# Multiplying the two convolution matrices first, and projecting once instead of twice

## The chip, the cores and the metric

The kernel runs on one core of a Trainium2 chip. The metric is the device time of one execution in microseconds (us), as the median of several runs. The core has five engines with instruction streams of their own: PE (TensorE, matmuls, with PEld for its weight loads), DVE (VectorE), ACT (ScalarE), POOL (GpSimd) and SP (SyncE), and 16 DMA engines. Streams wait for each other through semaphores.

## The reference, cut to what matters

Four layers work on 6250 nodes of 256 features: attention over edges, a mixture of experts with two experts per token, two graph convolutions in a row, and a second mixture. The change touches the two convolutions and what leads to them.

```python
def _gcn_conv(x, edge_index, W, b, num_nodes):
    ...                                     # self-loops added, dis = rsqrt(in-degree)
    norm = dis[src] * dis[dst]
    h = x @ W
    msg = h[src] * norm[:, None]
    out = jax.ops.segment_sum(msg, dst, num_segments=num_nodes)
    return out + b

z = _gcn_conv(x, edge_index, W1, b1, n)     # W1, W2: 256 x 256, b1, b2: 256
z = _gcn_conv(z, edge_index, W2, b2, n)
z = jnp.where(z >= 0, z, prelu_a[None, :] * z)

x = x + _L0_ffn_ref(_layernorm(x)[None], ...)[0]
x = x + _L1_gnn_ref(_layernorm(x), edge_index, ...)
```

With A for the sum over edges and S for the scaling by `dis`, a convolution is S A S x W + b. Between the two convolutions of this layer stands no nonlinear function.

## The kernel before

The nodes lie in SBUF as TL = 50 tiles of 128 rows (one row per partition) by 256 features, in f32. The program is a sequence of stages; each is a block in which every engine gets its own instruction stream, and each ends with a barrier of all engines. The stages around the change, in order:

1. `combine_and_project` ("cp" in the names). SP loads the kept nodes in two parts (`load_kept`), the first matrix W1 into `w`, and the edge list `m.records`. GpSimd gathers the expert result rows, 100 gathers in groups of 5 tiles. VectorE works in five groups of ten tiles: it adds the gathered rows, weighted, to the nodes (20 multiply-adds), takes the rows' statistics (ScalarE gives the square root), normalizes, and feeds pairs of tiles to the projection. The projected and scaled rows go to `m.acc` and, by SP, to the DRAM table `m.table1`.
2. `convolution` ("conv1"): 880 steps. In each GpSimd gathers 128 rows of the table by edge, VectorE writes a one-hot matrix, PE multiplies the two, and VectorE adds the result to a node tile in `m.acc`. There are 22 buffers for gathered rows.
3. `project_again` ("pa"): SP loads W2 and the bias. Per pair of tiles VectorE makes the rows z = dis * acc + b1, the projection multiplies by W2, VectorE scales by `dis` and writes `m.acc`, and SP stores the pair to `m.table2`.
4. `convolution` ("conv2") on `m.table2`, and then `second_mixture_route`.

The class `Project` is the projection of 25 pairs of tiles. Per pair, PE transposes the four 128x128 quarters into PSUM (`turn`, line 433), ScalarE copies them to SBUF (`copy`, line 461), PE multiplies them by `w` (`product`, line 443; four f32 products, shown as eight instructions), and VectorE takes the result (`scaled_post`, line 1743). It has two buffers of each kind, and the order on PE is written out: the transposes of pair i+1 stand ahead of the products of pair i. `store_pairs` (line 505) is SP's loop: it waits until a pair is done, and issues its store of 256 KB.

Names in the trace: `all_big` is one large SBUF tile from which most of the stages' memory is cut (`acc`, `w`, `row`, `rowT`, gathered rows), `second_x` the nodes, `table` the DRAM tables, `in_gw` and `in_gb` the convolutions' matrices and biases.

Of the kernel before, what the change touches and what calls it, by code (L numbers as in the profile page):

```python
# [22 lines left out]
ALU = mybir.AluOpType  # L23
ACT = mybir.ActivationFunctionType
AX = mybir.AxisListType

P = 128
N = 6250
D = 256
# [1140 lines left out]
def combine_memory(cx, topk):  # L1170
    c = cx
    c.rows = [cx.sb(f"crow{s}", [P, topk, CT, D]) for s in range(2)]
    c.s_pass = cx.sem("cpass")
    c.s_in = [cx.sem(f"cin{s}") for s in range(2)]
    c.s_used = [cx.sem(f"cused{s}") for s in range(2)]
    return c
# [61 lines left out]
def row_of(ap):  # L1238

    return ap.rearrange("(a n) -> a n", a=1).to_broadcast([P, ap.shape[0]])  # L1240
# [397 lines left out]
def combine_and_project(nc, m, a):  # L1638


    with ExitStack() as stack:
        cx = Ctx(nc, stack, "cp", Arena(m.big, m.free, BIG))
        stats_memory(cx, GT)
        c = combine_memory(cx, 2)
        w = cx.sb("w", [P, DC, D])
        project = Project(nc, cx, D, m.ident, w)
        s_w, s_list, s_store = cx.sem("w"), cx.sem("list"), cx.sem("store")
        s_first, s_rest = cx.sem("x_first"), cx.sem("x_rest")
        s_var, s_sd, s_ch = cx.sem("var"), cx.sem("sd"), cx.sem("ch")
# [2 lines left out]
        def groups(engine, group):  # L1652

            group(0, 0)
            with engine.Fori(0, (TL // GT - 1) // 2) as i:
                for j in range(2):
                    group(i * 2 + (j + 1), (1 + j) * GP % 2)

        @block.sync
        def _(sp):  # L1660
            load_kept(sp, m, s_first, s_rest)
            sp.dma_start(w[:], a["gw1"].rearrange("(c p) o -> p c o", p=P)).then_inc(s_w, 16)
            sp.dma_start(m.records[:], m.list_b.rearrange("(p c) t -> p c t", p=P)).then_inc(s_list, 16)
            store_pairs(sp, m.table1, lambda i: m.acc[:, bass.ds(i * (2 * D), 2 * D)].rearrange("p (t d) -> p t d", d=D),
                        project.s_post, s_store)
            sp.wait_ge(s_list, 16)
# [4 lines left out]

        @block.tensor
        def _(pe):
            pe.wait_ge(s_w, 16)
            project.tensor(pe)

        @block.scalar
        def _(act):
            def group(g, q):
                act.wait_ge(s_var, g + 1)  # L1680
                nc.scalar.activation(cx.sd[:], cx.var[:], ACT.Sqrt).then_inc(s_sd, 1)
                for k in range(GP):
                    project.copy(act, g * GP + k, (q + k) % 2)

            groups(act, group)

        @block.vector
# [50 lines left out]
def scaled_post(nc, m, project):  # L1738
    def post(pair, p):

        for j in range(2):
            t = pair * 2 + j
            ins = nc.vector.tensor_scalar(m.acc[:, bass.ds(t * D, D)], project.ps_h[p][:, j, :], m.dis[:, bass.ds(t, 1)],
                                          None, ALU.mult)
        return ins
    return post


def project_again(nc, m, a):

    with ExitStack() as stack:
        cx = Ctx(nc, stack, "pa", Arena(m.big, m.free, BIG))
        w = cx.sb("w", [P, DC, D])
        bias = cx.sb("bias", [P, D])
        project = Project(nc, cx, D, m.ident, w)
        s_w, s_store, s_ch = cx.sem("w"), cx.sem("store"), cx.sem("ch")
        block = stack.enter_context(nc.Block())

        @block.sync
        def _(sp):  # L1760
            sp.dma_start(w[:], a["gw2"].rearrange("(c p) o -> p c o", p=P)).then_inc(s_w, 16)
            sp.dma_start(bias[:], row_of(a["gb1"])).then_inc(s_w, 16)
            store_pairs(sp, m.table2, lambda i: m.acc[:, bass.ds(i * (2 * D), 2 * D)].rearrange("p (t d) -> p t d", d=D),
                        project.s_post, s_store)

        @block.tensor
        def _(pe):
            pe.wait_ge(s_w, 32)
            project.tensor(pe)

        @block.scalar
        def _(act):
            project.scalar(act)

        @block.vector
        def _(dve):
            v = nc.vector
            ch = Chain(dve, s_ch)
            dve.wait_ge(s_w, 32)

            def make(pair, p):
                for j in range(2):
                    t = pair * 2 + j
                    ins = v.scalar_tensor_tensor(project.row[p][:, j, :], m.acc[:, bass.ds(t * D, D)],
                                                 m.dis[:, bass.ds(t, 1)], bias[:], ALU.mult, ALU.add)
                return ins

            project.vector(dve, ch, make, scaled_post(nc, m, project), 0)


def second_mixture_route(nc, m, a, experts_w):
# [174 lines left out]
def program(nc, a):  # L1966
    with ExitStack() as stack:
# [46 lines left out]

            experts(nc, m, "ea", first, MT0, ACT.Gelu, m.out0, scatter_second)
        with ExitStack() as held:
            m.x = Ctx(nc, held, "second").sb("x", [P, TL * D])
            share(m, CUT_B)
            combine_and_project(nc, m, a)
            convolution(nc, m, "conv1", m.table1)  # L2020
            project_again(nc, m, a)
            convolution(nc, m, "conv2", m.table2)
            second_mixture_route(nc, m, a, second)
        experts(nc, m, "eb", second, MT1, ACT.Relu, m.out1, None)
# [79 lines left out]
```

## Time and profile before

| | us |
|---|---|
| median of 3 runs | 6694.47 (6690.37 to 6696.04) |
| profiled execution | 6697.78 |
| its span in the trace | 6696.1 |
| `combine_and_project` | about 3410 to 3582 |
| first convolution | about 3582 to 4700 |
| `project_again` | about 4701 to 4768 |
| second convolution | about 4768 to 5885 |

| engine | busy us (share of the span) |
|---|---|
| PE | 4954.8 (74%) |
| DVE | 3428.6 (51%) |
| ACT | 1568.6 (23%) |
| POOL | 4251.5 (63%) |

The shares are means over stages with different limits, so they don't tell what one stage waits for. The clock column in the windows (PEclk) is the TensorE clock that was granted, as a share of 2.4 GHz; its two levels are 1.2 and 2.4 GHz, 0.50 and 1.00. An entry such as [0.43 <-PE pa_ps_h L443] behind an instruction is the idle time of its engine ahead of it, and what ended it.

### The profile page before, as it was taken

The page shows a single profiled execution, that of the slowest core. Times are in us where ns is not written, and L with a number is a line of the kernel's source. Part 1 is how long each engine was busy: PE and PEld are TensorE (multiplying, and loading weights), DVE is VectorE, ACT ScalarE, POOL GpSimd, SP SyncE. Part 2 cuts the span into 40 slices and gives each one's busy share as a digit, 9 for nine tenths or more (in the row PEclk, how much of TensorE's full clock was granted, in tenths as well). Part 3 has the DMA queues.
Part 4 walks back from the last instruction along what each step waited for, and adds up shares of the span by engine and source line. Part 5 has one row for each costly group of instructions (what it writes and reads, how often), then busy time and mean ns, then how long its engine had stood idle before and what let it go on. Part 6 is the DMA issues. An engine that isn't in the chain of part 4 may idle for free. (4 is left out here: it accounts for less than half of the span.)

```text
span 6696.1 us, 110169 instructions
## 1 busy us (share of the span) xinstructions
PE 4954.8 (74%) x22818; PEld 3366.2 (50%) x22819; DVE 3428.6 (51%) x10700; ACT 1568.6 (23%) x3647; POOL 4251.5 (63%) x4380
## 2 busy tenths in 40 slices
PE   5688977777777433999946887777787887733992
PEld 3453336666666333999943333333433333323992
DVE  7687666666666661111145555554555555463115
ACT  0005654444444212555510000000000000001551
POOL 5777627777777556777765777777377777702003
PEclk7768989999999756999976666666766666655996
DMA  4100014444444632111133333334333333442113
GB/s 148 37 1 1 1 43 107 106 106 106 105 106 105 87 111 97 37 37 37 37 130 105 104 105 105 105 105 100 100 105 105 105 105 105 101 127 79 36 36 124
DMA packets 309052, 569.16 MB, mean 85 GB/s; under 512 B 99544, under 2 KB 204338, under 8 KB 307520
## 3 DMA queue, kind: packets, MB, share of 16 engines
q0 software_dynamic: 189424, 409.56, 24.3%
q1 hardware_dynamic: 96048, 136.12, 6.0%
q10 hardware_dynamic: 23328, 21.24, 0.9%
q14 instruction: 230, 1.88, 0.1%
q8 instruction: 22, 0.36, 0.0%
HBM read 469.64 MB, written 96.96 MB: 85 GB/s over the span
## 5 line engine op out<-in xcount | busy, mean ns | idle before, releaser
L519 POOL DMA_INDIRECT all_big<-table,all_big x2784 | 2676.5, 961 | 1121.6 <-issue 845.7
L747 PE MATMUL conv_ps_o<-all_big 128*128 128x256 f32 x3520 | 1774.0, 615 | 468.0 <-DMA all_big<-table,all_big 219.9
L747 PEld LDWEIGHTS conv_ps_o<-all_big 128*128 128x128 f32 x3520 | 794.5, 277 | 1446.9 <-DVE all_big L758 1128.1
L767 DVE TENSOR_TENSOR all_big<-all_big,conv_ps_o 128x256 f32 x1760 | 741.4, 421 | 1090.4 <-PE conv_ps_o L747 977.1
L193 POOL DMA_INDIRECT list_b<-first_place_b x831 | 811.7, 977 | 304.9 <-issue 261.7
L193 POOL DMA_INDIRECT list_a<-all_big x449 | 453.9, 1011 | 185.6 <-issue 140.7
L589 PE MATMUL att_ps_o<-all_big 128*128 128x256 f32 x2048 | 528.7, 405 | 35.6 <-DVE all_denom L643 34.3
L758 DVE TENSOR_SCALAR all_big<-all_lane_row,all_big 128x128 f32<-128x128 f32 x1760 | 526.7, 299 | 14.3 <-issue 14.2
L1189 POOL DMA_INDIRECT all_big<-results,all_out_gather x150 | 161.3, 1075 | 523.8 <-PEq L1890 437.9
L603 PE MATMUL att_ps_a<-all_ident_h,all_big 128*128 128x128 bf16 x1024 | 232.2, 227 | 291.7 <-DMA all_big<-table,all_big 262.2
L589 PEld LDWEIGHTS att_ps_o<-all_big 128*128 128x128 f32 x2048 | 399.7, 206 | 88.5 <-DVE all_denom L643 36.6
L1052 PE MATMUL ea_ps_h<-ea_xT,ea_own 128*128 128x128 f32 x3392 | 398.9, 276 | 0.0
L605 PE MATMUL att_ps_a<-all_ident,all_big 128*128 128x128 f32 x2048 | 398.1, 318 | 0.0
L1052 PEld LDWEIGHTS ea_ps_h<-ea_xT,ea_own 128*128 128x128 f32 x3392 | 390.2, 193 | 0.1
L1363 PE MATMUL pre_moved<-all_big 128*128 128x512 f16 x1528 | 362.3, 379 | 36.6 <-ACT all_big L1387 36.6
L1061 PE MATMUL ea_ps_y<-all_big,ea_hT 128*128 x1696 | 383.4, 379 | 0.0
L605 PEld LDWEIGHTS att_ps_a<-all_ident,all_big 128*128 128x128 f32 x2048 | 332.2, 204 | 13.7
L1151 DVE TENSOR_TENSOR ea_y<-ea_ps_y,ea_b 128x256 f32<-128x256 f32 x106 | 45.0, 425 | 567.3 <-PE ea_ps_y L1061 567.3
L1061 PEld LDWEIGHTS ea_ps_y<-all_big,ea_hT 128*128 128x128 f32 x1696 | 314.2, 190 | 38.4
L1105 ACT ACTIVATE ea_hT<-ea_ps_h,ea_b 128x128 f32<-128x128 f32 x848 | 241.5, 368 | 336.9 <-PE ea_ps_h L1052 329.1
L1387 ACT ACTIVATE all_big<-all_big,pre_value 128x128 f16<-128x128 f16 x764 | 264.8, 394 | 132.4 <-PE pre_moved L1363 96.8
L461 ACT ACTIVATE all_big<-pa_ps_t 128x512 f32<-128x512 f32 x25 | 14.9, 597 | 1170.5 <-PE pa_ps_t L433 1170.5
(301 smaller groups left out, 6352.3 us busy)
## 6 DMA issues: line engine op xcount, KB each, us to landing
all_big<-table,all_big POOLq DMA_INDIRECT x2784, 2.8
slots<-all_big SPq DMA_DIRECT2D x1, 13568.0 KB
ea_x<-slots SPq DMA_DIRECT2D x106, 128.0 KB
results<-ea_y ACTq DMA_DIRECT2D x106, 128.0 KB
list_b<-first_place_b POOLq DMA_INDIRECT x831, 2.2
table<-all_big SPq DMA_DIRECT2D x50, 256.0 KB
all_big<-in_e0w SPq DMA_DIRECT2D x1, 8192.0 KB
all_big<-in_e0w SPq DMA_DIRECT2D x2, 4096.0 KB, 16.9
```

The source lines that it names most:

```text
L193: pool.indirect_dma_start(out=records, out_offset=bass.IndirectOffsetOnAxis(ap=place[0:lanes, c, 0:1], axis=0), in_=place[0:lanes, c, 1:3] ...
L519: pool.indirect_dma_start(out=rows[s][:, j, :], out_offset=None, in_=table, in_offset=bass.IndirectOffsetOnAxis(ap=records[:, u * G + j, 0 ...
L589: ins = nc.tensor.matmul(ps_o[p][:], prob[p][:, j * P:(j + 1) * P], rows[s][:, j, 0:D], start=j == 0, stop=j == G - 1)
L605: ins = nc.tensor.matmul(ps_a2[p][:, cols], a2, m.ident[:], start=False, stop=True)
L747: ins = nc.tensor.matmul(ps_o[p][:], onehot[p][:, j, :], rows[s][:, j, :], start=j == 0, stop=j == G - 1)
L758: v.tensor_scalar(onehot[s % 2][:, 0, :], m.lane_row[:], key[:, bass.ds(u, 1)], None, ALU.is_equal)\
L767: v.tensor_tensor(acc, acc, ps_o[s % 2][:], ALU.add).then_inc(s_acc, 1)
L1052: ins = nc.tensor.matmul(ps_h[p][:, c * P:(c + 1) * P], own[p][:, at:at + P], xT[p][:, d * P:(d + 1) * P], start=d == 0, stop=d == DC - 1)
L1061: ins = nc.tensor.matmul(ps_y[p][:], hT[p][:, c * P:(c + 1) * P], w2[:, bass.ds(e * (HC * D) + c * D, D)], start=c == 0, stop=c == HC - 1)
L1105: nc.scalar.activation(hT[p][:, c * P:(c + 1) * P], ps_h[p][:, c * P:(c + 1) * P], func, bias=b1[:, bass.ds(e * HC + c, 1)]).then_inc(s_h, 1)
L1363: ins = nc.tensor.matmul(moved[h][:, at:end], held[p][h][:], to[p][:, at:end], start=first, stop=last)
L1387: ins = nc.scalar.activation(held[p][h][:], hot[p][:], ACT.Copy, scale=value[h][:, bass.ds(n, 1)])
```

## The change

W1 W2 and the row b1 W2 are computed once, at the start of `combine_and_project`: SP loads both matrices and b1 (as two columns, one value per partition), PE transposes W1, multiplies it by W2, and multiplies b1, spread over 128 columns, by W2; ScalarE copies the transposed matrix, the bias product (to `m.gb12`, a new SBUF tile that lives until the second convolution) and the product (to `w`). The one projection then uses `w`. Between the convolutions `scale_again` takes the place of `project_again`: per pair of tiles VectorE computes acc * dis + gb12 in place, ScalarE multiplies by `dis` in place, and SP stores the pair.

```diff
@@ combine_and_project
+        w1 = cx.sb("w1", [P, DC, D])
+        w2 = cx.sb("w2", [P, DC, D])
+        w1T = cx.sb("w1T", [P, DC, D])
         w = cx.sb("w", [P, DC, D])
+        b1 = cx.sb("b1", [P, DC])
...
-            sp.dma_start(w[:], a["gw1"].rearrange("(c p) o -> p c o", p=P)).then_inc(s_w, 16)
+            sp.dma_start(w1[:], a["gw1"].rearrange("(c p) o -> p c o", p=P)).then_inc(s_w, 16)
+            sp.dma_start(w2[:], a["gw2"].rearrange("(c p) o -> p c o", p=P)).then_inc(s_w, 16)
+            for j in range(DC):
+                sp.dma_start(b1[:, j:j + 1], a["gb1"][j * P:(j + 1) * P].rearrange("(p c) -> p c", c=1)).then_inc(s_w, 16)
...
-            pe.wait_ge(s_w, 16)
+            pe.wait_ge(s_w, 64)
+            for j in range(DC):
+                for c in range(DC):
+                    ins = nc.tensor.transpose(ps_wt[:, j, c * P:(c + 1) * P], w1[:, c, j * P:(j + 1) * P], m.ident[:])
+            ins.then_inc(s_wt, 1)
+            for j in range(DC):
+                nc.tensor.matmul(ps_b[:], b1[:, j:j + 1].to_broadcast([P, P]), w2[:, j, :], start=j == 0, stop=j == DC - 1)
+            pe.wait_ge(s_w1T, 1)
+            for c in range(DC):
+                for j in range(DC):
+                    ins = nc.tensor.matmul(ps_w[:, c, :], w1T[:, j, c * P:(c + 1) * P], w2[:, j, :], start=j == 0,
+                                           stop=j == DC - 1)
+            ins.then_inc(s_both, 1)
+            pe.wait_ge(s_whole, 1)
             project.tensor(pe)
...
+            act.wait_ge(s_wt, 1)
+            nc.scalar.activation(w1T[:], ps_wt[:], ACT.Copy).then_inc(s_w1T, 1)
+            act.wait_ge(s_both, 1)
+            nc.scalar.activation(m.gb12[:], ps_b[:], ACT.Copy)
+            nc.scalar.activation(w[:], ps_w[:], ACT.Copy).then_inc(s_whole, 1)
             groups(act, group)
...
-def project_again(nc, m, a):
...
+def scale_again(nc, m):
...
+        part = lambda t: m.acc[:, bass.ds(t * D, D)]
+        weight = lambda t: m.dis[:, bass.ds(t, 1)]
...
+            store_pairs(sp, m.table2, lambda i: m.acc[:, bass.ds(i * (2 * D), 2 * D)].rearrange("p (t d) -> p t d", d=D),
+                        s_post, s_store)
...
+        def _(dve):
+            with dve.Fori(0, TL // 2) as i:
+                for j in range(2):
+                    t = i * 2 + j
+                    ins = nc.vector.scalar_tensor_tensor(part(t), part(t), weight(t), m.gb12[:], ALU.mult, ALU.add)
+                ins.then_inc(s_mid, 1)
...
+        def _(act):
+            with act.Fori(0, TL // 2) as i:
+                act.wait_ge(s_mid, i + 1)
+                for j in range(2):
+                    t = i * 2 + j
+                    ins = nc.scalar.activation(part(t), part(t), ACT.Copy, scale=weight(t))
+                ins.then_inc(s_post, 1)
...
-            project_again(nc, m, a)
+            scale_again(nc, m)
```

On VectorE, the loop between the two convolutions stood so before (one of the two pairs of a turn; rows marked ISA and REGISTER_ALU set registers, `pa_ps_h` is the projection's result in PSUM):

```order
L1784 ISA
L1784 REGISTER_ALU
L1784 SCALAR_TENSOR_TENSOR all_big<-all_big,all_dis 128x256
L1784 ISA
L1784 SCALAR_TENSOR_TENSOR all_big<-all_big,all_dis 128x256
L1743 ISA
L1743 REGISTER_ALU
L1743 TENSOR_SCALAR all_big<-pa_ps_h,all_dis 128x256
L1743 ISA
L1743 TENSOR_SCALAR all_big<-pa_ps_h,all_dis 128x256
```

and stands so now, as a whole loop of one pair a turn:

```order
L1794 ISA
L1797 REGISTER_ALU
L1797 SCALAR_TENSOR_TENSOR all_big<-all_big,all_dis,second_gb 128x256
L1797 ISA
L1797 SCALAR_TENSOR_TENSOR all_big<-all_big,all_dis,second_gb 128x256
L1794 REGISTER_ALU
L1794 COMPARE_AND_BRANCH
```

The rows that read the projection's result are gone, and no row of the loop reads what another engine has written in it.

On ScalarE, at the start of `combine_and_project`, ahead of the first group's square root (line 1681 before, 1705 now; `cp_ps_wt`, `cp_ps_b` and `cp_ps_w` are the transposed W1, the bias product and the matrix product in PSUM):

```order
 L1091 DMA results<-ea_y 128x256 x2
-L1681 ACT_TABLE_LOAD
-L1681 ACTIVATE all_big<-all_big 128x10
+L1710 ACTIVATE all_big<-cp_ps_wt 128x512
+L1712 ACTIVATE second_gb<-cp_ps_b 128x256
+L1713 ACTIVATE all_big<-cp_ps_w 128x512
+L1705 ACT_TABLE_LOAD
+L1705 ACTIVATE all_big<-all_big 128x10
 L461 ACTIVATE all_big<-cp_ps_t 128x512 x5
```

Three copies have come in ahead, and the table load now stands behind them. On SP, in the same place, the loads ahead of the edge list:

```order
 L1634 DMA second_x<-kept_x 128x2560
 L1635 DMA second_x<-kept_x 128x10240
-L1662 DMA all_big<-in_gw 128x2x256
-L1663 DMA all_big<-list_b 128x1764
+L1670 DMA all_big<-in_gw 128x2x256
+L1671 DMA all_big<-in_gw 128x2x256
+L1673 DMA all_big<-in_gb 128x1 x2
+L1674 DMA all_big<-list_b 128x1764
```

Three loads more stand between the nodes and the edge list.

## Rows read from the trace of the kernel before

**Rows 1.** The page: its head.

```profile
span 6696.1 us, 110169 instructions
```

**Rows 2.** Windows: length, busy PE, PEld, DVE, ACT, POOL (x); PEclk, DMA share, GB/s.

```profile
3584.00:4700.00 1116.00, 885.13 (x1760) 395.93 (x1760) 564.83 (x1758) 0.00 (x0) 833.23 (x880) 0.64 0.38 104
...
4705.00:4764.00 59.00, 58.19 (x300) 48.75 (x300) 40.68 (x99) 14.93 (x25) 0.00 (x0) 0.95 0.31 103
...
4768.30:5886.00 1117.70, 888.88 (x1760) 398.57 (x1760) 563.39 (x1760) 0.00 (x0) 832.76 (x880) 0.63 0.38 103
```

**Rows 3.** Timeline: start us, us, engine, line, operation [idle <-releaser]; second projection's middle.

```profile
4750.91 0.88 DVE L1743 TENSOR_SCALAR all_big<-pa_ps_h,all_dis 128x256 f32 x2 [0.43 <-PE pa_ps_h L443]
...
4751.11 1.89 PE L443 MATMUL pa_ps_h<-all_big 128*128 128x256 f32 x8
...
4755.35 0.88 DVE L1743 TENSOR_SCALAR all_big<-pa_ps_h,all_dis 128x256 f32 x2 [0.43 <-PE pa_ps_h L443]
```

**Rows 4.** Timeline, GpSimd's first gather of the second convolution.

```profile
4768.32 0.94 POOL L519 DMA_INDIRECT all_big<-table,all_big  x1 [83.29 <-ACTq L719]
```

**Rows 5.** Timeline, start of the second projection.

```profile
4700.77 0.40 SPq L1761 DMA_DIRECT2D all_big<-in_gw  x1
...
4704.31 1.67 DVE L1784 SCALAR_TENSOR_TENSOR all_big<-all_big,all_dis 128x256 f32<-128x256 f32 x4 [4.67 <-DMA all_big<-in_gb]
```

**Rows 6.** Timeline, three places where VectorE runs without stops.

```profile
3442.84 3.37 DVE L1709 BATCH_NORM_STATS2 all_big<-second_x 128x6 f32<-128x256 f32 x10
...
5891.16 4.05 DVE L1856 SCALAR_TENSOR_TENSOR all_big<-all_big,all_dis 128x256 f32 x10 [6.07 <-DMA all_big<-in_slope]
...
5960.22 19.18 DVE L341 BATCH_NORM_STATS2 all_big<-second_x  x50 [0.61 <-DVE second_x L1865]
```

**Rows 7.** Groups by line, ScalarE: busy us, mean ns | idle before.

```profile
L1105 ACT ACTIVATE ea_hT<-ea_ps_h,ea_b 128x128 f32<-128x128 f32 x848 | 241.5, 368 | 336.9 <-PE ea_ps_h L1052 329.1 <-issue 3.4
...
L708 ACT ACTIVATE all_big<-all_big 128x512 f32<-128x512 f32 x256 | 180.7, 706 | 0.0
```

**Rows 8.** Timeline, ScalarE in the expert stage, four in a row.

```profile
3299.67 1.14 ACT L1105 ACTIVATE ea_hT<-ea_ps_h,ea_b 128x128 f32<-128x128 f32 x4 [2.49 <-PE ea_ps_h L1052]
```

**Rows 9.** Line 505, the stores: duration ns min/median/max, first and last start.

```profile
L505 SPq DMA_DIRECT2D table<-all_big x75: 378/379/412, 153.6 to 4764.6; - x75
```

**Rows 10.** Timeline, opening of the combining stage.

```profile
3410.09 1.28 ACT L1681 ACT_TABLE_LOAD   x1 [20.75 <-PEq L166]
...
3411.32 0.43 SPq L1662 DMA_DIRECT2D all_big<-in_gw  x1
...
3433.78 4.19 DVE L1704 SCALAR_TENSOR_TENSOR second_x<-all_big,all_out_weight,second_x 128x256 f32<-128x256 f32 x10 [38.24 <-DMA all_big<-results,all_out_gather]
...
3447.82 0.21 ACT L1681 ACTIVATE all_big<-all_big 128x10 f32<-128x10 f32 x1 [36.45 <-DVE all_big L372]
...
3450.08 1.94 PE L433 MATMUL cp_ps_t<-all_ident,all_big 128*128 128x128 f32 x8 [55.10 <-DVE all_big L1717]
...
3451.85 3.37 PE L443 MATMUL cp_ps_h<-all_big 128*128 128x256 f32 x8
```

**Rows 11.** DMA issues of 3408 to 3460: KB each, median us to landing.

```profile
all_big<-in_gw SPq DMA_DIRECT2D x1, 256.0 KB, 21.1
```

**Rows 12.** Timeline, last steps of the first convolution.

```profile
4696.52 0.50 PEld L747 LDWEIGHTS conv_ps_o<-all_big 128*128 128x128 f32 x2 [1.19 <-issue]
...
4696.55 2.52 PE L747 MATMUL conv_ps_o<-all_big 128*128 128x256 f32 x4 [0.50 <-DMA all_big<-table,all_big]
4697.85 0.50 PEld L747 LDWEIGHTS conv_ps_o<-all_big 128*128 128x128 f32 x2 [0.83 <-issue]
```

**Rows 13.** Windows at the second convolution's start, columns of rows 2.

```profile
4772.00:4776.00 4.00, 2.84 (x6) 1.00 (x4) 1.86 (x6) 0.00 (x0) 3.02 (x4) 0.50 0.36 102
...
4780.00:4790.00 10.00, 6.60 (x18) 2.80 (x17) 5.81 (x20) 0.00 (x0) 7.56 (x9) 0.84 0.36 106
```

**Rows 14.** Waits in the second convolution: us in total, times, longest.

```profile
POOL all_big L519 <- issue: 267.8, 879, 0.3
```

More of the change, by code:

```diff
@@ L1644, in combine_and_project @@
         c = combine_memory(cx, 2)
+        w1 = cx.sb("w1", [P, DC, D])
+        w2 = cx.sb("w2", [P, DC, D])
+        w1T = cx.sb("w1T", [P, DC, D])
         w = cx.sb("w", [P, DC, D])
+        b1 = cx.sb("b1", [P, DC])
         project = Project(nc, cx, D, m.ident, w)
+        ps_wt, ps_w = cx.pb("ps_wt", [P, DC, D]), cx.pb("ps_w", [P, DC, D])
+        ps_b = cx.pb("ps_b", [P, D])
+        s_wt, s_w1T, s_both = cx.sem("wt"), cx.sem("w1T"), cx.sem("both")
+        s_whole = cx.sem("whole")
         s_w, s_list, s_store = cx.sem("w"), cx.sem("list"), cx.sem("store")
@@ L1746, in scaled_post @@
     return post
-def project_again(nc, m, a):
+def scale_again(nc, m):
     with ExitStack() as stack:
         cx = Ctx(nc, stack, "pa", Arena(m.big, m.free, BIG))
[L1753 to L1756, printed above, removed]
+        s_mid, s_post, s_store = cx.sem("mid"), cx.sem("post"), cx.sem("store")
         block = stack.enter_context(nc.Block())
+        part = lambda t: m.acc[:, bass.ds(t * D, D)]
+        weight = lambda t: m.dis[:, bass.ds(t, 1)]
@@ L1759, in _ @@
         @block.sync
         def _(sp):
-            sp.dma_start(w[:], a["gw2"].rearrange("(c p) o -> p c o", p=P)).then_inc(s_w, 16)
-            sp.dma_start(bias[:], row_of(a["gb1"])).then_inc(s_w, 16)
             store_pairs(sp, m.table2, lambda i: m.acc[:, bass.ds(i * (2 * D), 2 * D)].rearrange("p (t d) -> p t d", d=D),
[L1764 to L1769, printed above, removed]
+                        s_post, s_store)
@@ L1771, in _ @@
+        @block.vector
+        def _(dve):
[4 more added lines that the diff above has]
+                ins.then_inc(s_mid, 1)
         @block.scalar
         def _(act):
[L1773 to L1781, printed above, removed]
-                for j in range(2):
[L1783 to L1788, printed above, removed]
+            with act.Fori(0, TL // 2) as i:
+                act.wait_ge(s_mid, i + 1)
+                for j in range(2):
+                    t = i * 2 + j
+                    ins = nc.scalar.activation(part(t), part(t), ACT.Copy, scale=weight(t))
+                ins.then_inc(s_post, 1)
@@ L2016, in program @@
         with ExitStack() as held:
-            m.x = Ctx(nc, held, "second").sb("x", [P, TL * D])
+            sx = Ctx(nc, held, "second")
+            m.x = sx.sb("x", [P, TL * D])
+            m.gb12 = sx.sb("gb12", [P, D])
             share(m, CUT_B)
```

## The prediction, made before the change was run

> **What bounds the kernel now.** No engine fills the whole span of 6696.1 us [rows 1], so I read the run stage by stage. The change touches two stages: the one that combines expert rows and projects them (3410 to 3582 us) and the second projection between the two convolutions (4700.8 to 4768.3 us). The windows by stage come first [rows 2]: both convolutions last about 1117 us with the same busy times, GpSimd at 833 us; PE is near its full time (58.19 of 59.00 us) only in the second projection. So this stage is bound by PE. The timeline of its middle shows how: VectorE's scaling waits for the products (0.43 us in the first row), and two pairs of tiles take from 4750.91 to 4755.35, 4.44 us or 2.22 us a pair [rows 3]. Nothing else runs beside it: GpSimd's first gather of the second convolution starts at 4768.32, after 83.29 us of idleness [rows 4]. All of the stage is therefore on the path, and what it loses in length the end of the run gains, if the convolution behind it keeps its length.
>
> **What the stage becomes.** The second projection's transposes, products and ScalarE copies go, and so does its load of weights. That load cost a wait at the front: SP issued it at 4700.77, and VectorE's first row came at 4704.31, after 4.67 us of idleness [rows 5]. What is left, per pair of tiles: two VectorE multiply-adds, two ScalarE scalings in place, one store. The three form a pipeline, so its pace is that of the slowest, and I price each.
>
> VectorE: ten multiply-adds of the same form took 4.05 us, so about 0.40 each. The loop adds something: ten statistics in a straight line took 3.37 us (0.337 each), fifty in a loop of two per turn 19.18 us (0.384 each), so 2 x 0.047 = 0.09 us a turn [rows 6]. A pair is 2 x 0.40 + 0.09 = 0.90 us; without the loop's cost it would be 0.81.
>
> ScalarE: no row shows a 256-wide scaling by a per-partition operand. Activations with such an operand (as bias) took 368 ns at 128 wide and 706 ns at 512 wide [rows 7]; a line between gives 368 + (706 - 368)/3 = 481 ns. Four in a row took 1.14 us [rows 8] where four times 368 is 1.47, so each hides 0.11 us behind the one before. A pair is then 2 x 0.37 = 0.74 us at best and 2 x 0.48 plus some 0.15 of loop = 1.1 us at worst.
>
> The store: SP spends 0.38 us on issuing one [rows 9] and some 0.2 us on registers and branch (estimate, from the small gaps around it), under 0.65 in all. The DMA engines had a share of 0.31 over 59.00 us in which 25 stores went out [rows 2], so one store keeps all 16 busy for 0.31 x 59.00/25 = 0.73 us. Both are shorter than VectorE's pair.
>
> So VectorE's 0.90 is nearest to being the limit, with ScalarE close behind; I take **0.93 us a pair**, 23.3 us for 25, with 0.81 and 1.25 as ends (the upper one if ScalarE's worst case and waits between the engines add up).
>
> **The sum for this stage.** The first multiply-add can start about 0.3 us behind the point where SP started before, at 4701.1. VectorE ends at 4724.4. ScalarE's last pair follows, 0.95 us, and 0.2 us to the issue of the last store: 4725.5. Before, the last store was issued at 4764.6 and the first gather followed at 4768.3, 3.7 us later [rows 4, 9]; landing, barrier and the convolution's start are untouched, so this stays. New start of the second convolution: 4729.2 instead of 4768.3, **39.1 us earlier**. With 0.81 a pair it is 42, with 1.25 it is 31.
>
> **What the first stage pays.** It gains three loads: a second weight matrix and two loads of one bias value per partition on SP's queue, ahead of the edge list; 4 transposes, 2 + 4 products on PE; three ScalarE copies. Only the end of PE's preparation counts, and it is covered: PE's first transposes waited 55.10 us for VectorE and began at 3450.08, and ScalarE's first square root ran at 3447.82 [rows 10]. The first weight matrix was issued at 3411.32 [rows 10] and landed after 21.1 us, at 3432.4 [rows 11]. The second adds at least the 0.73 us of a 256 KB transfer. The bias loads are in pieces of four bytes, which no row here shows; the nearest are the four small loads ahead of the routing stage, after which VectorE had idled 6.07 us from the end of the convolution [rows 6]. So all four have landed between 3433.1 and 3439.2; I take 3436, since they are issued some 20 us ahead of that and only queue. Then at the prices of the stage's own first pairs: 4 transposes 0.97 us (8 took 1.94), 2 bias products 0.84 x 2 = 1.69 and 4 products 3.37 us [rows 10], 0.2 us to ScalarE, and copies of 0.4 and 0.7 us: 7.3 us, done at 3443.3. The table load that stood at the stage's front (3410.09) now stands behind these copies; with its 1.28 us ScalarE is ready at 3444.6, 3.2 us before the square root. The copy of the transposed weights lies beside the bias products. So the preparation costs **nothing**, with VectorE's combination of expert rows as its cover. Without that cover it would cost its 7.3 us; with the latest landing ScalarE would be ready at 3447.8, with nothing to spare.
>
> On the table load a rule makes the cover thinner. The row has 1.28 us for it. The Trainium skill (ScalarE: Activation LUTs, "What ACT_TABLE_LOAD costs") gives about 2.66 us for a switch, the load and a drain behind it. By that page ScalarE would be ready at 3446.0 instead of 3444.6, still ahead of 3447.82; the sum stays, the rival on this stage gains some weight.
>
> What is not covered is the traffic: VectorE's first combination waited for gathers until 3433.78 [rows 10], when the loads were still running, and 256 KB more on the same engines can delay the gathers by up to 0.73 us. Later groups wait for VectorE's release of their buffers, so a delay is handed on. I take 0.5 us, between 0 and 1.5. Below nothing is possible as well: PE has run shortly before the first pair, so its first products may be faster; at most the 1.5 us by which 3.37 exceeds the later 1.89 for eight [rows 3, 10].
>
> **The sum.** 39.1 - 0.5 = 38.6 us off. The profiled execution lasted 6697.78 us (its span 6696.1) and would become 6659.2; it lay 3.3 us over the median of the three runs, 6694.47, so the forecast for the median is **6655.9 us**.
>
> **The rivals.**
> (a) The pace is not VectorE's. Three engines and the DMA share one in-place buffer in a loop that isn't unrolled; if each turn costs ScalarE or SP 1.1 to 1.4 us (waiting for the semaphore, registers, the branch), 25 x 0.17 to 0.47 = 4 to 12 us more: 6660 to 6668. For it: ScalarE's worst case is 1.1 already. Against it: waits are ahead of time when VectorE leads.
> (b) The preparation shows. If the four-byte pieces land 5 to 8 us later than I take, at 3441 to 3444, ScalarE is ready at 3449.6 to 3452.6 and the projection starts 2 to 5 us late: 6658 to 6661.
> (c) Slower: the second convolution loses what the stage gains. PE now rests for the whole scaling stage instead of working at a granted clock of 0.95 [rows 2]. At the low level (1.2 GHz) two steps took 2.52 us, 1.26 each, with 1.33 from one weight load to the next [rows 12], while GpSimd brings a gather each 1.25. If PE stayed at the low level throughout, 880 steps x 0.08 = 70 us, and 6655.9 + 70 = 6726. It decides from 39/880 = 0.044 us a step on, 1.29 us. Against it: already before, the clock was 0.50 at 4772 to 4776 after a rest of some 8 us, and 0.84 from 4780 on [rows 13]; GpSimd had nothing but its own 0.3 us between 880 gathers [rows 14], and both convolutions took 1116 to 1118 us.
> The rule that speaks for (c) is that of the Trainium skill (TensorE: Matmul & The Clock Gate, "What's actually happening"): the throttled state is the default, and activity releases it. The trace agrees in both directions, and by the same rule the convolution's own matmuls raise the clock again, as they did at 4780.
> (d) No change: the engines take turns instead of overlapping, VectorE 0.9, ScalarE 1.0 and a wait of 0.3 for each hand-over; 2.2 us a pair give the old length, less the 4 us of the weight load: 6690. Nothing in the code forces this; VectorE doesn't wait for anybody.
>
> **How the numbers follow.** Forecast with a pair at 0.81 to 1.05 us: 0.77, 6652 to 6659. (a) 0.13, (b) 0.05, (c) 0.03, (d) 0.02. All but (c) and (d) are faster by more than 0.2% (13 us, about what a measurement of this kernel can tell from no change): faster 0.95, same 0.02, slower 0.03. The range reaches from the quickest pair with 3 us for the scatter of the runs, 6694.5 - 42.5 - 3 = 6649, to (a)'s upper part, 6667.
>
> **What would show it.** In the profile after: the stage between the convolutions about 28 us long and its 25 stores some 0.93 us apart; PE, no transposes there; VectorE's multiply-adds without waits; the two convolutions still near 1117 us; the first stage's PE preparation over by 3444 and its first projection transposes still released by VectorE at about 3450. It would be wrong if the stores stand over 1.2 us apart, if the second convolution grows, or if PE's first transposes wait for ScalarE's copy of the product.

## The result, and the profile after

| | before | changed |
|---|---|---|
| median, us | 6694.47 (5 runs, 6690.37 to 6696.04) | 6657.2 (5 runs, 6656.36 to 6662.27) |
| profiled execution, us | 6697.78 | 6657.06 |
| its span, us | 6696.1 | 6655.4 |

The ratio is 0.9947, with a 95% interval of 0.9933 to 0.9962: 37 us less, 25 to 45 us by the interval. The forecast was 6655.9 us.

The page's head, which answers to [rows 1]:

```profile
span 6655.4 us, 109505 instructions
```

The stretch between the convolutions, in the timeline of the changed kernel (start us, us, engine, line, operation, idle time and its releaser). It answers to [rows 4, 5]:

```profile
4695.41 0.42 DVE L767 TENSOR_TENSOR all_big<-all_big,conv_ps_o 128x256 f32 x1 [1.29 <-PE conv_ps_o L747]
4697.29 19.88 DVE L1797 SCALAR_TENSOR_TENSOR all_big<-all_big,all_dis,second_gb 128x256 f32 x50 [1.46 <-PEq L166]
4698.35 20.05 ACT L1806 ACTIVATE all_big<-all_big,all_dis  x50 [1126.82 <-DVE all_big L1797]
4699.48 22.74 SPq L505 DMA_DIRECT2D table<-all_big  x25
...
4725.49 0.94 POOL L519 DMA_INDIRECT all_big<-table,all_big  x1 [44.80 <-ACTq L719]
```

The last addition of the first convolution ends at 4695.83, the first gather of the second starts at 4725.49: 29.66 us. Before, the same two points lay at 4699.64 and 4768.32: 68.68 us. The difference is 39.0 us. VectorE and ScalarE run without a stop for 20 us each, 0.80 us a pair. SP's 25 stores take longer than either: 22.74 us from the first issue to the end of the last, so (22.74 - 0.38)/24 = 0.93 us from one to the next. (0.38 us is the length of SP's store instruction itself.) ScalarE is done at 4718.40, but the last store is issued at 4699.48 + 22.74 - 0.38 = 4721.84, 3.4 us later.

Both convolutions and the stores' stretch as windows (length, busy PE, PEld, DVE, ACT, POOL with counts; PEclk, DMA share, GB/s). They answer to [rows 2]:

```profile
3579.00:4696.00 1117.00, 871.16 (x1760) 389.00 (x1760) 566.21 (x1761) 0.00 (x0) 833.54 (x880) 0.65 0.38 103
4725.50:5843.40 1117.90, 888.21 (x1760) 398.14 (x1760) 564.83 (x1760) 0.00 (x0) 833.81 (x880) 0.63 0.38 103
```

```profile
4699.50:4722.00 22.50, 0.00 (x0) 0.00 (x0) 17.67 (x45) 18.90 (x48) 0.00 (x0) 0.50 0.83 270
```

The convolutions have kept their lengths, with GpSimd at 833 us in each. While the stores go out, the DMA engines' share is 0.83, up from 0.31, but not full.

The opening of the combining stage, timeline of the changed kernel, against [rows 10]:

```profile
3403.94 0.33 SPq L1634 DMA_DIRECT2D second_x<-kept_x  x1
...
3405.31 0.77 SPq L1671 DMA_DIRECT2D all_big<-in_gw  x1
3406.12 1.04 SPq L1673 DMA_DIRECT2D all_big<-in_gb  x2
...
3426.81 4.19 DVE L1733 SCALAR_TENSOR_TENSOR second_x<-all_big,all_out_weight,second_x 128x256 f32<-128x256 f32 x10 [38.05 <-DMA all_big<-results,all_out_gather]
...
3429.96 1.11 PE L1688 MATMUL cp_ps_wt<-all_ident,all_big 128*128 128x128 f32 x4 [41.77 <-DMA all_big<-in_gb]
...
3433.48 4.17 DVE L1733 SCALAR_TENSOR_TENSOR second_x<-all_big,all_out_weight,second_x 128x256 f32<-128x256 f32 x10 [2.48 <-DMA all_big<-results,all_out_gather]
...
3435.61 0.59 ACT L1713 ACTIVATE all_big<-cp_ps_w 128x512 f32<-128x512 f32 x1
3436.21 1.28 ACT L1705 ACT_TABLE_LOAD   x1
...
3442.87 0.21 ACT L1705 ACTIVATE all_big<-all_big 128x10 f32<-128x10 f32 x1 [5.37 <-DVE all_big L372]
...
3445.07 1.94 PE L433 MATMUL cp_ps_t<-all_ident,all_big 128*128 128x128 f32 x8 [9.78 <-DVE all_big L1746]
```

PE starts the preparation when the bias has landed (releaser `in_gb`), 26.0 us behind SP's first load; the product is in SBUF at 3436.2, 32.3 us behind it. The square root still waits 5.37 us for VectorE, and the first projection transposes 9.78 us. So nobody waits for the preparation. But VectorE's second set of additions now waits 2.48 us for gathers; before it was 0.55 us.

By stages (each run's own points: SP's first load of the nodes, first gather and last addition of each convolution, end of the span):

| us | start of the combining stage | combining | first convolution | between | second convolution | rest |
|---|---|---|---|---|---|---|
| before | 3410.5 | 172.6 | 1116.6 | 68.7 | 1116.8 | 811.0 |
| changed | 3403.9 | 175.5 | 1116.4 | 29.7 | 1117.9 | 812.0 |

The two profiled executions differ by 40.7 us. 39.0 of these are the change's; 6.5 lie ahead of every edit, in stages that are the same, and 4.8 us go the other way behind that, 2.9 of them in the combining stage. How much of the last is the change, and what set the stores' 0.93 us, these numbers don't tell. The experiments take up these two, and the clock of the rival (c).

### The profile page after: what moved, and what is told of

The parts are those of the page before. It is cut to its first block and busy times, and to the rows that moved or that the text cites. A ratio compares the mean times of both kernels' runs of the same rounds, so it can differ in the third digit from the quotient of the medians.

```text
span 6655.4 us, 109505 instructions
## 1 busy us (share of the span) xinstructions
PE 4905.9 (74%) x22534; PEld 3328.2 (50%) x22535; DVE 3408.0 (51%) x10650; ACT 1576.5 (24%) x3675; POOL 4244.2 (64%) x4380
## 5 line engine op out<-in xcount | busy, mean ns | idle before, releaser
L193 POOL DMA_INDIRECT list_b<-first_place_b x831 | 812.0, 977 | 304.9 <-issue 261.9
```

Of the source, the lines that this page charges most:

```text
L193: pool.indirect_dma_start(out=records, out_offset=bass.IndirectOffsetOnAxis(ap=place[0:lanes, c, 0:1], axis=0), in_=place[0:lanes, c, 1:3] ...
```

## The experiments

**The stores written out.** In the changed kernel the loop of `store_pairs` between the convolutions is replaced by 25 stores with fixed addresses.

```diff
-            store_pairs(sp, m.table2, lambda i: m.acc[:, bass.ds(i * (2 * D), 2 * D)].rearrange("p (t d) -> p t d", d=D),
-                        s_post, s_store)
+            out = m.table2.rearrange("(t p) r -> p t r", p=P)
+            for i in range(TL // 2):
+                sp.wait_ge(s_post, i + 1)
+                sp.dma_start(out[:, i * 2:i * 2 + 2, :], m.acc[:, i * (2 * D):(i + 1) * (2 * D)]
+                             .rearrange("p (t d) -> p t d", d=D)).then_inc(s_store, 16)
+            sp.wait_ge(s_store, 16 * (TL // 2))
```

> The 25 stores between the convolutions are written out one by one instead of in a loop, so SP computes no addresses and takes no branch. In the changed kernel ScalarE's 50 scalings took 20.05 us (0.80 a pair), but the 25 stores stood 0.93 us apart, and the stretch from the first convolution's last addition to the second's first gather was 29.66 us. Theory (SP's turn of the loop sets the pace: about 0.6 us of listed instructions and the rest between them): the stores then follow ScalarE, 0.80 us apart, and the stretch falls by about 3 us, to 26.5. Rival (each store's issue or its 256 pieces cost SP or the descriptor hardware 0.93 us): the stores stay 0.93 us apart, the stretch near 29.7. In both the time moves by 3 us at most, which the runs can't tell; the trace decides.

Timeline:

```profile
4699.79 20.05 ACT L1810 ACTIVATE all_big<-all_big,all_dis  x50 [1128.13 <-DVE all_big L1801]
4700.72 19.51 SPq L1792 DMA_DIRECT2D table<-all_big  x25
...
4723.50 0.94 POOL L519 DMA_INDIRECT all_big<-table,all_big  x1 [42.61 <-ACTq L719]
```

The stores now take (19.51 - 0.38)/24 = 0.80 us each, ScalarE's pace, and the stretch is 26.3 us instead of 29.7. The same bytes in the same pieces went out faster, so neither the pieces nor the DMA engines were the limit: it was SP's turn of the loop. The DMA engines are the next limit, though, and close: in the window of the written-out stores (columns as above) their share is 0.96, which is 0.96 x 19.50/25 = 0.75 us a store.

```profile
4700.70:4720.20 19.50, 0.00 (x0) 0.00 (x0) 17.91 (x46) 19.14 (x48) 0.00 (x0) 0.50 0.96 313
```

What such a turn consists of stands in SP's instructions of two turns of the changed kernel (the loop's line and the store's line in one window of 1.9 us: duration ns min/median/max, first and last start):

```profile
L503 SPq ALU_OP  x2: 37/37/37, 4710.2 to 4711.1; - x2
L503 SPq COMPARE_BRANCH  x2: 45/45/45, 4710.2 to 4711.2; - x2
L503 SPq FUSED_REGOPS  x2: 41/41/41, 4710.4 to 4711.3; - x2
```

```profile
L505 SPq DMA_DIRECT2D table<-all_big x3: 378/379/379, 4709.7 to 4711.6; - x3
L505 SPq FUSED_REGOPS  x2: 74/74/74, 4710.5 to 4711.4; - x2
L505 SPq MOVE table<-all_big x2: 29/29/29, 4710.6 to 4711.5; - x2
```

They add up to 379 + 37 + 45 + 41 + 74 + 29 = 605 ns. The other 0.33 us of the turn are between the instructions; what fills them the trace doesn't say.

**Four tiles a store.** The loop is kept, but with 12 turns of 512 KB and one last store of 256 KB.

```diff
-            store_pairs(sp, m.table2, lambda i: m.acc[:, bass.ds(i * (2 * D), 2 * D)].rearrange("p (t d) -> p t d", d=D),
-                        s_post, s_store)
+            out = m.table2.rearrange("(t p) r -> p t r", p=P)
+            with sp.Fori(0, TL // 4) as i:
+                sp.wait_ge(s_post, i * 2 + 2)
+                sp.dma_start(out[:, bass.ds(i * 4, 4), :], m.acc[:, bass.ds(i * (4 * D), 4 * D)]
+                             .rearrange("p (t d) -> p t d", d=D)).then_inc(s_store, 16)
+            sp.wait_ge(s_post, TL // 2)
+            sp.dma_start(out[:, TL - 2:TL, :], m.acc[:, (TL - 2) * D:TL * D]
+                         .rearrange("p (t d) -> p t d", d=D)).then_inc(s_store, 16)
+            sp.wait_ge(s_store, 16 * (TL // 4 + 1))
```

> The loop of stores is kept, but one store takes four tiles (512 KB), 12 of them and a last one of two tiles. Theory (cost per turn of SP's loop): 13 turns of about 0.93 us fit beside ScalarE's 20 us, the last store is issued right behind ScalarE's last pair, the stretch is 26 to 27 us. Rival (cost per piece or per byte: 0.93 us for 256 KB whatever the number of issues): the stores stand 1.86 us apart, and the stretch stays at 29 to 30 us. If the DMA engines were the limit, their share in the stretch would stand near 1 in the changed kernel; it should then stay there too.

```profile
4705.68 20.05 ACT L1813 ACTIVATE all_big<-all_big,all_dis  x50 [1128.12 <-DVE all_big L1804]
4707.61 17.91 SPq L1792 DMA_DIRECT2D table<-all_big  x12
4725.76 0.40 SPq L1795 DMA_DIRECT2D table<-all_big  x1
```

The stores stand (17.91 - 0.38)/11 = 1.59 us apart, twice ScalarE's 0.80, and the last one is issued at 4725.76, right behind ScalarE's end at 4725.73. The stretch is 27.2 us. The cost was per turn, as the theory says. (From the last issue to the first gather it takes 4.6 us here, about a microsecond more than with the smaller stores.)

**Without the second scaling.** ScalarE's block is left out, so one factor `dis` is missing from the stored rows, and the stores wait for VectorE.

```diff
...
-                        s_post, s_store)
+                        s_mid, s_store)
...
-        @block.scalar
-        def _(act):
-            with act.Fori(0, TL // 2) as i:
-                act.wait_ge(s_mid, i + 1)
-                for j in range(2):
-                    t = i * 2 + j
-                    ins = nc.scalar.activation(part(t), part(t), ACT.Copy, scale=weight(t))
-                ins.then_inc(s_post, 1)
```

> ScalarE's second scaling is left out (the second convolution then works on values that lack one factor); a store follows VectorE's pair directly. Theory (the stores' pace is SP's): the stores still stand 0.93 us apart, and the stretch falls only by ScalarE's lag of about 1 us, from 29.7 to 28.7. Rival (ScalarE's 0.80 a pair and its hand-over set the pace): the stores fall to VectorE's 0.80 us and the stretch by 3 to 4 us.

```profile
4714.18 19.88 DVE L1797 SCALAR_TENSOR_TENSOR all_big<-all_big,all_dis,second_gb 128x256 f32 x50 [1.49 <-PEq L166]
4715.28 22.74 SPq L505 DMA_DIRECT2D table<-all_big  x25
```

The stores keep their 22.74 us to the hundredth, and the stretch falls to 28.6 us, by ScalarE's lag alone. Half of the arithmetic gone is worth 1.1 us.

**Without the preparation.** The projection uses the first matrix alone, and the bias row is zero; scaling stage and stores stay. So the product of the matrices, the second matrix and the bias are left out of what is computed.

```diff
-            sp.dma_start(w1[:], a["gw1"].rearrange("(c p) o -> p c o", p=P)).then_inc(s_w, 16)
-            sp.dma_start(w2[:], a["gw2"].rearrange("(c p) o -> p c o", p=P)).then_inc(s_w, 16)
-            for j in range(DC):
-                sp.dma_start(b1[:, j:j + 1], a["gb1"][j * P:(j + 1) * P].rearrange("(p c) -> p c", c=1)).then_inc(s_w, 16)
+            sp.dma_start(w[:], a["gw1"].rearrange("(c p) o -> p c o", p=P)).then_inc(s_w, 16)
...
-            pe.wait_ge(s_w, 64)
...
-            pe.wait_ge(s_whole, 1)
+            pe.wait_ge(s_w, 16)
...
-            act.wait_ge(s_wt, 1)
-            nc.scalar.activation(w1T[:], ps_wt[:], ACT.Copy).then_inc(s_w1T, 1)
-            act.wait_ge(s_both, 1)
-            nc.scalar.activation(m.gb12[:], ps_b[:], ACT.Copy)
-            nc.scalar.activation(w[:], ps_w[:], ACT.Copy).then_inc(s_whole, 1)
...
+            v.memset(m.gb12[:], 0.0)
```

> The product of the matrices, the loads of the second matrix and of the bias, and the bias row are left out (the projection uses the first matrix alone, the bias row is zero); the scaling stage stays. The combining stage, from SP's first load to the first gather of the first convolution, took 172.6 us before and 175.5 changed, and VectorE's second set of additions in the first group began 28.05 and 29.54 us behind that load. Theory (the added loads delay the gathers on full DMA engines): the second set begins at about 28.0 us again and the stage is back at 172.6 to 173.5. Rival (PE's or ScalarE's added work delays the first projection): the second set stays at 29.5, but the first transposes, 41.13 us behind the load when changed, come at 39.6. Second rival (scatter of the stage from run to run): neither moves by a fixed amount.

```profile
3408.31 0.33 SPq L1634 DMA_DIRECT2D second_x<-kept_x  x1
...
3436.70 4.17 DVE L1712 SCALAR_TENSOR_TENSOR second_x<-all_big,all_out_weight,second_x 128x256 f32<-128x256 f32 x10 [0.56 <-DMA all_big<-results,all_out_gather]
...
3448.29 1.94 PE L433 MATMUL cp_ps_t<-all_ident,all_big 128*128 128x128 f32 x8 [54.81 <-DVE all_big L1725]
...
3464.14 4.26 DVE L1712 SCALAR_TENSOR_TENSOR second_x<-all_big,all_out_weight,second_x 128x256 f32 x10 [2.01 <-DMA all_big<-results,all_out_gather]
```

The last row is the second set of the second group of ten tiles. The same row in the changed kernel, and in the kernel before:

```profile
3460.72 4.26 DVE L1733 SCALAR_TENSOR_TENSOR second_x<-all_big,all_out_weight,second_x 128x256 f32 x10 [0.29 <-DVE second_x L1733]
```

```profile
3466.25 4.26 DVE L1704 SCALAR_TENSOR_TENSOR second_x<-all_big,all_out_weight,second_x 128x256 f32 x10 [1.62 <-DMA all_big<-results,all_out_gather]
```

The second set begins at 28.4 us behind the load again, with 0.56 us of waiting, and the first transposes at 40.0 (39.6 before, 41.1 changed). So the added loads do delay the front, through the gathers, by 1.0 us against the mean of the seven traces that have them (29.4, those of the changed kernel and of the runs below included). But the stage took 174.9 us all the same. The theory is right on the front and wrong on the stage: in the second group VectorE waited for gathers anyway, 2.0 us here and 1.6 us before, 0.3 us in the changed kernel. A front that is early waits there, and most of the delay is given back: this set starts 56.1 us behind the first load in the mean of the seven traces with the added loads, and 55.9 us in the mean of the three without them (this one and two of the kernel before).

**The changed kernel again, the stores written out, and later loads,** each timed in five rounds on one chip. The third has the stores written out, and loads the nodes' rest and the edge list only once the first twenty gathers have landed:

```diff
-            load_kept(sp, m, s_first, s_rest)
+            split = GT * D
+            sp.dma_start(m.x[:, 0:split], m.kept_x[:, 0:split]).then_inc(s_first, 16)
             sp.dma_start(w1[:], a["gw1"].rearrange("(c p) o -> p c o", p=P)).then_inc(s_w, 16)
...
+            sp.wait_ge(c.s_in[1], 16 * CT * 2)
+            sp.dma_start(m.x[:, split:TL * D], m.kept_x[:, split:TL * D]).then_inc(s_rest, 16)
             sp.dma_start(m.records[:], m.list_b.rearrange("(p c) t -> p c t", p=P)).then_inc(s_list, 16)
...
```

> The changed kernel as it is, beside the two that follow and the kernel before, on one chip. By the stages of the traces the change should be worth 39.0 us between the convolutions and 0 to 1.5 us less at the front: 36 to 40 us off the kernel before, whatever this chip's level is. If part of the measured 37 us came from stages that the change doesn't touch (the profiled executions differ by 6.5 us ahead of it), it would be 30 to 33 us here.

> The changed kernel with its 25 stores written out. By its trace the stretch between the convolutions is 26.3 us instead of 29.7: 3.4 us less than the changed kernel, about 0.05%, near the edge of what five rounds tell. Rival: what the stores gain is given back behind them (the second convolution's gathers read the table sooner after its last write), and the times are alike.

> As the one before, and in the combining stage the 5 MB of the nodes' rest and the edge list are loaded only once the first twenty gathers have landed; the two matrices and the bias come ahead of them. Theory (at the front the DMA engines are full, and what is queued decides when VectorE starts): the second set of additions begins at about 27.2 us behind SP's first load (twenty gathers at 1.25 us and a landing of 2.2) instead of 29.5, and the stage is some 2 us shorter than the changed kernel's. Rival (the later groups absorb the front: in the trace without preparation a front 1.2 us earlier ended at 174.9 us all the same): the stage keeps its 173 to 175.5 us, or grows if the rest of the nodes now lands after 49 us, when the second group needs it.

| five rounds, one chip | median us | ratio to before (95%) | combining stage us | between us |
|---|---|---|---|---|
| before (9 runs) | 6697.47 | | | |
| changed | 6658.84 (6654.85 to 6662.15) | 0.9944 (0.9930 to 0.9957) | 174.4 | 29.7 |
| stores written out | 6654.07 (6643.44 to 6657.39) | 0.9937 (0.9923 to 0.9950) | 173.7 | 26.3 |
| and later loads | 6652.76 (6650.02 to 6654.53) | 0.9934 (0.9921 to 0.9948) | 171.2 | 26.3 |

The change is worth 38.6 us here, within the 36 to 40 expected. The interval, 29 to 47 us, also holds the 30 to 33 of the other expectation, so the times alone don't exclude that some of the first 37 us came from elsewhere. The traces speak for the whole: the stretch between the convolutions is 29.7 us in both traces of the changed kernel, and 68.7 and 68.5 us in the two of the kernel before. The third version, timeline:

```profile
3404.52 0.33 SPq L1670 DMA_DIRECT2D second_x<-kept_x  x1
...
3419.02 4.17 DVE L1736 SCALAR_TENSOR_TENSOR second_x<-all_big,all_out_weight,second_x 128x256 f32<-128x256 f32 x10 [28.24 <-DMA all_big<-results,all_out_gather]
...
3431.77 4.17 DVE L1736 SCALAR_TENSOR_TENSOR second_x<-all_big,all_out_weight,second_x 128x256 f32<-128x256 f32 x10 [8.58 <-DMA all_big<-results,all_out_gather]
```

VectorE starts 14.5 us behind the load instead of 22.9, but the second set, whose gathers GpSimd has to issue first, comes at 27.3 us as expected; the stage is 3.2 us shorter than the changed kernel's on this chip, 2.5 us shorter than that of the version with only the stores written out, and the shortest of all traces. Here the second group has no wait for gathers (0.29 us), and the gain of the front stays. The five times of this version are all below the five of the changed kernel, but not below those of the version with the stores alone, and the intervals of the ratios overlap: only the traces tell what each part is worth.

**PE kept busy.** 100 products that nobody reads run on PE during the scaling stage (the records list each twice).

```diff
+        ps_idle = cx.pb("ps_idle", [P, P])
...
+        @block.tensor
+        def _(pe):
+            for n in range(100):
+                nc.tensor.matmul(ps_idle[:], m.ident[:], m.lane_row[:], start=True, stop=True)
```

> PE multiplies 100 idle products (nobody reads them) during the scaling stage, so that it doesn't rest between the convolutions. The second convolution took 1116.8 us before and 1117.9 to 1122.3 us in the four runs with a resting PE (the first one 1116.4 to 1120.6 in the same runs). Theory (GpSimd's gathers set the convolution's pace; the clock at its start doesn't matter): its length stays within 1.5 us of the first convolution's of the same run. Rival (the rest costs the second convolution its clock): it is shorter than the first one's by more than 1.5 us, and its first windows show a higher granted clock. The stage between stays at 29.7 us in both.

Windows, the columns as above: the scaling stage, then two at the start of the second convolution.

```profile
4703.00:4727.00 24.00, 23.93 (x200) 23.94 (x200) 19.89 (x50) 20.08 (x50) 0.00 (x0) 0.93 0.72 233
...
4735.00:4739.00 4.00, 3.56 (x7) 1.58 (x7) 1.24 (x4) 0.00 (x0) 3.09 (x4) 0.50 0.37 103
4739.00:4749.00 10.00, 9.46 (x17) 4.02 (x17) 4.95 (x16) 0.00 (x0) 7.57 (x9) 0.50 0.36 104
```

The same windows of the changed kernel:

```profile
4697.00:4725.00 28.00, 0.00 (x0) 0.00 (x0) 20.03 (x51) 20.05 (x50) 0.00 (x0) 0.50 0.72 234
4728.40:4732.40 4.00, 3.72 (x7) 1.74 (x8) 1.41 (x5) 0.00 (x0) 3.09 (x4) 0.50 0.39 113
4732.40:4742.40 10.00, 9.52 (x17) 4.03 (x18) 4.87 (x17) 0.00 (x0) 7.56 (x9) 0.50 0.36 105
```

With PE at a granted clock of 0.93 during the stage, the second convolution still starts at 0.50: between PE's last idle product and its first product of the convolution lie 8.1 us of rest in any case. It takes 1117.8 us, 0.9 more than the first one of this run, as with a resting PE. By this one trace the clock that PE had in the stage is worth nothing to the convolution. The stretch was 30.4 us, 0.7 longer than expected, because the stores took 23.45 us instead of 22.74: two of the 25 store instructions on SP took 703 and 764 ns instead of 379, which is the whole 0.71 us. Why those two, the trace doesn't say.

**Without the bias loads.** The bias is set to zero in SBUF instead of being loaded, so it is left out of what is computed.

```diff
-        s_whole = cx.sem("whole")
+        s_whole, s_b0 = cx.sem("whole"), cx.sem("b0")
...
-            for j in range(DC):
-                sp.dma_start(b1[:, j:j + 1], a["gb1"][j * P:(j + 1) * P].rearrange("(p c) -> p c", c=1)).then_inc(s_w, 16)
...
-            pe.wait_ge(s_w, 64)
+            pe.wait_ge(s_w, 32)
+            pe.wait_ge(s_b0, 1)
...
+            v.memset(b1[:], 0.0).then_inc(s_b0, 1)
```

> The two loads of the bias, 256 pieces of four bytes, are left out (the bias is set to zero in SBUF); the second matrix and all products stay. The second set of additions began 28.05 us behind SP's first load before, and 29.2 to 29.7 us in seven runs with the preparation. Theory (bytes on full DMA engines: the matrix's 256 KB at 0.73 us): it begins at 28.9 to 29.5 us, the bias adding 0.3 us at most. Rival (each small piece costs an engine as much time as a piece of 1 KB: 256 of them are as much as the matrix): about half of the 1.5 us goes, 28.7 us. Both have PE's first transposes of the preparation earlier; 26.0 us behind the load when changed.

```profile
3412.66 0.33 SPq L1634 DMA_DIRECT2D second_x<-kept_x  x1
...
3437.42 1.11 PE L1687 MATMUL cp_ps_wt<-all_ident,all_big 128*128 128x128 f32 x4 [40.88 <-DMA all_big<-in_gw]
```

PE's preparation starts 24.8 us behind the load instead of 26.0: with the bias, 1 KB in 256 pieces, it waits 1.2 us longer than for the matrix of 256 KB alone. That is no sign of slow pieces: in the changed kernel SP issues the second bias load about 1.3 us behind the second matrix, and from issue to landing the matrix takes 23.2 us, the two bias loads 23.0 and 23.2. The second set of additions began at 28.99 us. The seven traces with the bias loads and the old order of loads have 29.06 to 29.69, 29.4 in the mean, so this is 0.45 us below the mean and 0.1 below the lowest; the two traces of before have 28.05 and 28.4, the one without the preparation 28.4. It lies at the lower end of the theory's 28.9 to 29.5 and 0.3 us above the rival's 28.7. So this single trace, near the edge of the scatter, doesn't part the matrix from the bias.

**The kernel before, a second trace.**

> The kernel before, unchanged, for a second trace of its stages. In eight traces of kernels with the scaling stage the combining stage took 171.3 to 175.5 us, and the second convolution was 0.7 to 2.4 us longer than the first of the same run; in the one trace of before it was 172.6 us and 0.24 us. If the change costs the second convolution about a microsecond, the difference stays under 0.5 us here; if it is scatter, it lies between 0.5 and 2 us. For the combining stage 172.6 again would speak for a cost of the change of about 1.5 us, 174 to 175 for scatter.

The combining stage took 173.3 us, the second convolution 1118.7 us against 1117.5 us of the first, 1.2 more. So a second convolution that is a microsecond longer is no mark of the change. For the combining stage the case is weaker: 172.6 and 173.3 before; 175.5, 173.0, 174.1, 174.7, 174.4, 173.7 and 173.8 in the seven traces with the full preparation and the old order of loads, 174.2 in the mean. That is about 1.2 us more, of the same size as the scatter. By the starts of the second group's second set only 0.2 us of it can be the front's delay handed on; the rest arises behind that, and the trace without the preparation, 174.9 us, has it too. What stays open is whether the change costs this stage 0 or 1.5 us.

## Why the prediction came out right, and where its steps did not

**The stretch between the convolutions** was forecast at 39.1 us less and is 39.0 us less. The start of VectorE (forecast 1.46 us behind the last addition, at 4701.1 in the times of the kernel before; measured 1.46 us) and the 3.7 us from the last store's issue to the first gather (4721.84 to 4725.49, 3.65 us) held.

**The pace was right for the wrong reason.** The prediction took 0.93 us a pair, from VectorE's 0.90 with ScalarE close behind, and held SP to "under 0.65 in all". That step failed: SP's turn was 0.93 us, as the three experiments on the stores show, and it set the pace. The term that was to set it was mis-sized on the other side: VectorE needs 0.80 us a pair (19.88/25), because the 0.09 us a turn that the statistics rows suggested [rows 6] did not appear with multiply-adds. ScalarE, which follows VectorE pair by pair, took 0.80 as well (20.05/25), inside its bounds of 0.74 and 1.1. With SP at the predicted 0.65 the pace would have been 0.80, and the stretch some 3 us shorter, as in the run with the stores written out. That the two errors cancelled to the hundredth is luck. Rival (a) named the mechanism, a loop's turn on ScalarE or SP, but priced it at 1.1 us and more.

For ScalarE a single scaling took 494 ns in the median (491 to 507), where the line between two rows gave 481. The Trainium skill (ScalarE: Activation LUTs, "What ACT_TABLE_LOAD costs") has about 280 ns plus 0.833 ns an element for an activation with one per-partition operand, and an overlap of some 93 ns from one to the next. By these figures the estimate is 493 ns for 256 elements and 0.80 us for two in a row; the trace agrees with both.

**The preparation is covered,** as forecast: the product was in SBUF 32.3 us behind the first load (forecast 32.8: the last load landed 0.5 us later than taken, and PE's and ScalarE's work took 6.2 us instead of 7.3), and ScalarE was ready 5.4 us before the square root. Rival (b), the small pieces, did not show: they landed 26.0 us behind the load, where the forecast had 25.5. The table load's place cost nothing, whether the switch is 1.28 us or longer.

**The traffic at the front** was priced at 0.5 us between 0 and 1.5. At VectorE's second set it was 1.0 to 1.4 us (29.4 in the mean of seven traces, against 28.4 and 28.05 in the two of before), near the upper bound. The value taken counted the 256 KB alone; the run without the bias loads began 0.45 us earlier, but a single trace with this scatter doesn't settle whether the bias is the rest. "Later groups wait for VectorE's release of their buffers, so a delay is handed on" failed for this delay: the second group's wait for gathers took it up but for some 0.2 us.

**Rival (c)** falls by the changed kernel's own trace: PE had rested 33 us, and the second convolution took 1117.9 us, not 70 us more. Its clock did come up later: in windows of 4 us the first one with a granted clock above 0.6 begins 20 us behind the first gather (12 us before), at 0.64, and the next has 1.00. With the products that kept PE busy it came up later still, and the convolution took 1117.8 us. So when the clock rises at the start made no difference that these traces show. **Rival (d)** falls by the overlap in the timeline.

## What to carry to other kernels

When a stage loses its heaviest engine, price the next limit for every engine that takes part, SP's loop included: a turn of a loop with one DMA took 0.93 us where its instructions add up to 0.61, and 25 written-out stores removed 3.4 of the stage's 29.7 us. Behind that the DMA engines, at a share of 0.96, leave little more to take. A delay at the front of a stage is worth its size only if no later wait absorbs it: look for the first place where the delayed engine waits for somebody else. And the arithmetic of a product of constants that is needed late is free in a stage whose first user waits 55 us for data; its loads are not quite, as they compete with the loads that the stage does wait for.

## What the runs showed that was not expected

- A loop with one store on SP takes 0.93 us a turn, 0.33 of it outside the listed instructions; the same stores with fixed addresses followed every 0.80 us, at ScalarE's pace and with the DMA engines at 0.96.
- On VectorE, statistics took 0.047 us more each in a loop than in a straight line (0.384 and 0.337); multiply-adds took no more: 50 in 19.88 us, 0.40 each, as in a straight line.
- The 256 four-byte pieces of the bias were no slower than the 256 KB matrix ahead of them in the queue: from issue to landing they took 23.0 and 23.2 us, the matrix 23.2.
